# Routed feed-forward by halves of the batch, with tiles loaded by SyncE at row numbers from a table

**Profiler page.** One profiled execution on the slowest core, in us unless ns is written; L12 is line 12 of the kernel. 1 busy time (PEld: TensorE's weight loads), 2 busy tenths in 40 slices (PEclk: granted clock), 3 DMA queues, 4 the chain that ended last, 5 costly groups with the idle time before them and its releaser, 6 DMA issues.

```text
span 3684.4 us, 61178 instructions
## 1 busy us (share of the span) xinstructions
PE 2950.5 (80%) x20957; PEld 1996.0 (54%) x20957; DVE 2446.3 (66%) x6063; ACT 1604.1 (44%) x5581; POOL 956.2 (26%) x1063
## 2 busy tenths in 40 slices
PE   3679989999899999978999999999999995688100
PEld 2445555555555555545666666666666664566000
DVE  3557777777777777755777677777776775766333
ACT  2346666565656666642333333333333331577000
POOL 0000000000000000002333333333333332566677
PEclk9878888888888888888999899999999996899555
DMA  7100000000000000004444444545444442465565
GB/s 182 39 23 23 24 24 23 24 23 23 24 26 28 26 24 23 20 23 127 139 143 138 136 142 145 150 141 151 147 146 131 144 134 88 134 181 180 162 167 163
DMA packets 241955, 349.18 MB, mean 95 GB/s; under 512 B 40156, under 2 KB 202520, under 8 KB 237424
## 3 DMA queue, kind: packets, MB, share of 16 engines
q1 hardware_dynamic: 199151, 263.87, 23.9%
q0 software_dynamic: 39360, 79.55, 7.9%
q10 hardware_dynamic: 3136, 1.84, 0.2%
HBM read 189.13 MB, written 155.96 MB: 94 GB/s over the span
## 4 chain that ended last, share of the span: by engine, by line
PE 20%; DMA 11%; POOL 9%; issue 7%; DVE 5%; ACT 1%; SPq 0%; DVEq 0%; POOLq 0%
PE wide L1857 10%; POOL arena L784 5%; DMA expert_queries<-arena 3%; POOL arena L752 3%; DMA arena<-routed_rows,rowi 3%; DMA arena<-expert_queries,qidx 2%; DMA arena<-h_rows 2%; PE wide L1904 2%; PE wide L1893 1%; PE bank_p L1864 1%; POOL arena L774 1%; PE bank_c L1864 1%; DVE arena L1317 1%; PE bank_h L2015 1%; DVE stA L1430 1%
## 5 line engine op out<-in xcount | busy, mean ns | idle before, releaser
L860 ACT ACTIVATE arena<-arena 128x165 f32<-128x165 f32 x1536 | 645.7, 424 | 186.4 <-DVE arena L1223 186.4
L1217 DVE TENSOR_TENSOR arena<-wide,decay 128x990 f32<-128x990 f32 x256 | 302.5, 1182 | 228.8 <-PE wide L1711 228.5
L703 POOL COPY arena<-arena 128x192 f32<-128x192 f32 x128 | 40.8, 349 | 1316.6 <-DVE arena L1239 1316.6
L1857 PE MATMUL wide<-ow,arena 128*110 128x256 f32 x1536 | 347.7, 387 | 3.2 <-DVEq L1422 3.2
L1857 PEld LDWEIGHTS wide<-ow,arena 128*110 128x110 f32 x1536 | 271.7, 179 | 77.8 <-issue 11.4
L1223 DVE TENSOR_REDUCE arena<-arena 128x6 f32<-128x990 f32 x256 | 300.0, 1172 | 0.1
L860 ACT ACTIVATION_READ_ACCUMULATOR arena<-arena 128x1 f32 x1536 | 291.0, 189 | 0.0
L752 POOL DMA_INDIRECT arena<-expert_queries,qidx x192 | 200.3, 1043 | 192.5 <-DMA expert_queries<-arena 144.7
L1711 PE MATMUL wide<-arena 32*128 32x165 f32 (+1 forms) x4096 | 228.6, 385 | 0.0
L1234 DVE COPY arena<-bank_h 128x384 f32<-128x384 f32 (+1 forms) x384 | 209.5, 546 | 8.1 <-PE bank_h L1731 8.1
L784 POOL DMA_INDIRECT arena<-expert_rows,ypos_u x192 | 197.4, 1028 | 67.1 <-issue 56.0
(11 more groups left out here) (270 smaller groups left out, 6473.0 us busy)
## 6 DMA issues: line engine op xcount, KB each, us to landing
expert_queries<-arena SPq DMA_DIRECT2D x96, 440.0 KB
masks<-onehot_rows SPq DMA_DIRECT2D x32, 1320.0 KB, 8.2
rel_span<-arena SPq DMA_DIRECT2D x64, 493.5 KB, 4.2
expert_rows<-arena SPq DMA_DIRECT2D x180, 128.0 KB
arena<-h_rows SPq DMA_DIRECT2D x64, 330.0 KB
h_rows<-arena SPq DMA_DIRECT2D x32, 330.0 KB
arena<-rel_span SPq DMA_DIRECT2D x128, 82.5 KB
resid_rows<-resid SPq DMA_DIRECT2D x32, 330.0 KB
```

The source lines that it names most:

```text
L860: last = nc.scalar.activation(row, row, ACT.Exp, bias=lmax[:, place, 3 * (j % 2) + s:3 * (j % 2) + s + 1], scale=1.0, accum_out=sums[:, s, ...
L1217: nc.vector.tensor_tensor(lsc[:, place].rearrange("p s (h k) -> p h s k", h=2), both, same, ALU.mult).then_inc(ls_taken, 1)
L1857: i = mm(ACC[j // 2][0:TT, (j % 2) * D:(j % 2 + 1) * D], lhs(j), rhs, start=seq_start and j != 1, stop=last_, skip_group_check=True)
```

**Old kernel.**

- time, median of 3 runs: 3685.07 us (3680.05 to 3689.31)
- time of the profiled execution: 3686.22 us
- its span: 3684.4 us
- PE busy: 2950.5 us (80%)
- VectorE (DVE) busy: 2446.3 us (66%)
- ScalarE (ACT) busy: 1604.1 us (44%)
- GpSimd (POOL) busy: 956.2 us (26%)
- tile stores, first to last issue: 3154.2 to 3419.4 us
- gathers of the combination, first to last issue: 3422.0 to 3676.6 us

**Computes.**

```python
h = _layernorm(h)                       # 64 x 165 x 256
x = res + _moa(...)                     # mixture of attention experts
res = x
xn = _layer_norm(x, ln2_w, ln2_b)
gates = _topk_gates(xn @ gate_w, 2)     # two of 16 experts for each row
hid = relu(einsum('bsd,edh->bseh', xn, w1) + b1)
out = einsum('bseh,ehd,bse->bsd', hid, w2, gates) + einsum('bse,ed->bsd', gates, b2)
return res + out                        # and the block's input is added to that
```

**Modification.** The batch is routed in two halves of 16 pairs, each with its own stretch per expert (`STRIDE` rows, with 128 rows of zeros ahead), its own table of 98 tiles and its own `expert_rows`. A tile is 128 consecutive rows that end on the count, so that a short one reaches back into rows ahead of it; SyncE reads the first row's number from the table and loads the tile with a plain DMA, into four buffers in place of three. The zero rows are written by one DMA ahead of the mixture. The first half's table is made on VectorE during the mixture's steps for the second half, the second half's during the first tiles. 38 of the 96 units of the combination are placed between the tiles of the second half, with three residual buffers in place of two; the other 58 follow the last tile. There are 196 tiles in place of 180.

```diff
...
-        tiles = (tokens * TOP + EF * (FT - 1)) // FT
-        routed_dram = nc.dram_tensor("routed_rows", [EF * tokens, D], U32)
-        expert_dram = nc.dram_tensor("expert_rows", [tiles * FT, D], F32)
+        STRIDE = FT + tokens // 2
+        TH = (tokens // 2 * TOP + EF * (FT - 1)) // FT
+        tiles = 2 * TH
+        routed_dram = nc.dram_tensor("routed_rows", [2 * EF * STRIDE, D], U32)
+        expert_dram = [nc.dram_tensor(f"expert_rows{h}", [TH * FT, D], F32) for h in range(2)]
...
-        xg = within("ffn", [128, 3, D])
+        xg = within("ffn", [128, 4, D])
...
             sp.wait_ge(h1_out, 16 * pairs)
 
-            sp.wait_ge(bias_zero, 1)
+            sp.wait_ge(zeroed, 8)
+            pads = bass.AP(routed_dram[:, :].tensor, 0, [[D, FT], [STRIDE * D, 2 * EF], [1, D]])
+            sp.dma_start(pads, bass.AP(zrow[:, :].tensor, zrow[:, :].offset, [list(zrow[:, :].ap[0]), [0, 2 * EF], [1, D]]).bitcast(U32)).then_inc(pads_out, 16)
             every_step(sp, mixture_step)
 
 
-            sp.wait_ge(place_ready, pairs)
+            sp.wait_ge(x2_ready, pairs)
             sp.dma_start(b2b, t["L0_ffn_ff_b2"].partition_broadcast(128)).then_inc(b2_in, 16)
-            sp.dma_start(tnum, t["tile_numbers"][:, 0:tiles]).then_inc(b2_in, 16)
-            sp.dma_start(pnum, t["row_numbers"]).then_inc(b2_in, 16)
+            sp.wait_ge(map_ready, 1)
+            sp.wait_ge(pads_out, 16)
+
+            def load_tile(k):
+                if k >= 4:
+                    sp.wait_ge(x_turned, k - 3)
+                if k == TH:
+                    sp.wait_ge(map_ready, 2)
+                    sp.wait_ge(routed, 16 * 6 * pairs)
+                r = sp.value_load(start_u[0:1, k:k + 1], min_val=0, max_val=2 * EF * STRIDE - FT)
+                sp.dma_start(xg[:, k % 4, :].bitcast(U32), routed_dram[bass.ds(r, FT), :]).then_inc(x_got[k % 4], 16)
+
+            def store_tile(k):
+                sp.wait_ge(y_ready, k + 1)
+                sp.dma_start(expert_dram[k // TH][k % TH * FT:(k % TH + 1) * FT, :], ysb[:, k % 3, :]).then_inc(y_out[k % 3], 16)
+
+            rows = out.rearrange("b s d -> (b s) d")
+
+            def load_residual(n):
+                if n >= 3:
+                    sp.wait_ge(finished, 16 * (n - 2))
+                sp.dma_start(rsd[:, n % 3], resid_dram[n * PAIR:(n + 1) * PAIR, :].rearrange("(c p) d -> p c d", p=TT)).then_inc(rsd_in[n % 3], 16)
+
+            def store_pair(n):
+                sp.wait_ge(summed, 3 * n + 3)
+                if n:
+                    sp.wait_ge(finished, 16 * n)
+                sp.dma_start(rows[n * PAIR:(n + 1) * PAIR, :].rearrange("(c p) d -> p c d", p=TT), rsd[:, n % 3]).then_inc(finished, 16)
+
+            for k in range(3):
+                load_tile(k)
+            stored_pairs = 0
             for k in range(tiles):
-                sp.wait_ge(y_ready, k + 1)
-                sp.dma_start(expert_dram[k * FT:(k + 1) * FT, :], ysb[:, k % 3, :]).then_inc(y_out[k % 3], 16)
-            sp.wait_ge(stored, 16 * pairs)
-            rows = out.rearrange("b s d -> (b s) d")
-            for n in range(pairs + 1):
-                if n < pairs:
-                    if n >= 2:
-                        sp.wait_ge(finished, 16 * (n - 1))
-                    sp.dma_start(rsd[:, n % 2], resid_dram[n * PAIR:(n + 1) * PAIR, :].rearrange("(c p) d -> p c d", p=TT)).then_inc(rsd_in[n % 2], 16)
-                if n:
-                    sp.wait_ge(summed, 3 * n)
-                    sp.dma_start(rows[(n - 1) * PAIR:n * PAIR, :].rearrange("(c p) d -> p c d", p=TT), rsd[:, (n - 1) % 2]).then_inc(finished, 16)
+                if k + 3 < tiles:
+                    load_tile(k + 3)
+                if k == 2:
+                    sp.wait_ge(stored, 16 * pairs)
+                if k == TH:
+                    for n in range(3):
+                        load_residual(n)
+                store_tile(k)
+                if k >= TH + 18 and (k - TH - 18) % 7 == 0:
+                    store_pair(stored_pairs)
+                    stored_pairs += 1
+                    load_residual(stored_pairs + 2)
+            for n in range(stored_pairs, pairs):
+                store_pair(n)
+                if n + 3 < pairs:
+                    load_residual(n + 3)
             sp.wait_ge(finished, 16 * pairs)
...
-            pool.wait_ge(routed, 16 * 6 * pairs)
-            pool.wait_ge(map_ready, 1)
-            for k in range(tiles):
-                if k >= 3:
-                    pool.wait_ge(x_turned, k - 2)
-                pool.indirect_dma_start(xg[:, k % 3, :].bitcast(U32), None, routed_dram[:, :],
-                                        bass.IndirectOffsetOnAxis(ap=rowi[:, k:k + 1], axis=0)).then_inc(x_got[k % 3], 16)
-            for b in range(3):
-                pool.wait_ge(y_out[b], 16 * ((tiles - b + 2) // 3))
-            pool.wait_ge(ypos_ready, 1)
             for u in range(3 * pairs):
                 n, j = divmod(u, 3)
+                if u % (3 * pairs // 2) == 0:
+                    h = 2 * u // (3 * pairs)
+                    pool.wait_ge(ypos_ready, h + 1)
+                    for b in range(3):
+                        pool.wait_ge(y_out[b], 16 * (((h + 1) * TH - b + 2) // 3))
                 if u >= 4:
                     pool.wait_ge(summed, u - 3)
                 for k in range(TOP):
-                    pool.indirect_dma_start(yg[:, u % 4, k, :], None, expert_dram[:, :],
+                    pool.indirect_dma_start(yg[:, u % 4, k, :], None, expert_dram[2 * n // pairs][:, :],
                                             bass.IndirectOffsetOnAxis(ap=ypos_u[:, 6 * n + 3 * k + j:6 * n + 3 * k + j + 1], axis=0)).then_inc(y_got[u % 4], 16)
...
+                if m == pairs // 2:
+                    link(nc.vector.tensor_copy(carryA[:], carry[:]))
+                    linked()
...
+                if k == pairs // 2 + 2:
+                    map_counts(0, carryA)
+                if pairs // 2 + 3 <= k < pairs // 2 + 11:
+                    for e in range(2 * (k - pairs // 2 - 3), min(2 * (k - pairs // 2 - 3) + 2, EF - 1)):
+                        map_expert(e)
+                if k == pairs // 2 + 11:
+                    map_tiles(0)
                 restart()
...
+            def map_counts(h, cr):
+
+                linked()
...
+            def map_expert(e):
+
+                linked()
+                link(nc.vector.tensor_scalar(past[:], tcap[:], upto[0:1, 0, e:e + 1], None, ALU.is_ge))
+                linked()
+                link(nc.vector.tensor_tensor(who[:], who[:], past[:], ALU.add))
+                link(nc.vector.scalar_tensor_tensor(out=start[:], in0=past[:], scalar=step_c[0:1, e:e + 1], in1=start[:], op0=ALU.mult, op1=ALU.add))
+
+            def map_tiles(h):
+
+                linked()
+                link(nc.vector.scalar_tensor_tensor(out=start[:], in0=tcap[:], scalar=float(FT), in1=start[:], op0=ALU.mult, op1=ALU.add))
+                link(nc.vector.tensor_copy(who_u[:, h * TH:(h + 1) * TH], who[:]))
+                linked()
+                nc.vector.tensor_copy(start_u[:, h * TH:(h + 1) * TH], start[:]).then_inc(map_ready, 1)
...
+            def expert_places(h, e):
+
+                mine = slice(h * pairs // 2, (h + 1) * pairs // 2)
+                linked()
+                link(nc.vector.tensor_scalar(hit[:], keep[:, mine, 1, :], float(e), moved[0:TT, h, e:e + 1], ALU.is_equal, ALU.mult))
+                linked()
+                link(nc.vector.tensor_tensor(ypos[:, mine], keep[:, mine, 2, :] if e == 0 else ypos[:, mine], hit[:], ALU.add))
+
+            def places_done(h):
+
+                linked()
+                per = pairs // 2 * TOP * 3
+                nc.vector.tensor_copy(ypos_u[:, h * per:(h + 1) * per], ypos[:, h * pairs // 2:(h + 1) * pairs // 2].rearrange("p n k -> p (n k)")).then_inc(ypos_ready, 1)
+
+            def combine(u):
+
+                n, j = divmod(u, 3)
+                dve.wait_ge(y_got[u % 4], 32 * (u // 4 + 1))
+                if j == 0:
+                    dve.wait_ge(rsd_in[n % 3], 16 * (n // 3 + 1))
+                row = rsd[:, n % 3, j, :]
+                link(nc.vector.scalar_tensor_tensor(out=row, in0=yg[:, u % 4, 0, :], scalar=keep[:, n, 0, j:j + 1], in1=row, op0=ALU.mult, op1=ALU.add))
+                linked()
+                nc.vector.scalar_tensor_tensor(out=row, in0=yg[:, u % 4, 1, :], scalar=keep[:, n, 0, 3 + j:4 + j], in1=row, op0=ALU.mult, op1=ALU.add).then_inc(summed, 1)
+
+            meant = {TH + 12 + (u * 9) // 4: u for u in range(38)}
+            combined = 0
             held = {}
+            dve.wait_ge(map_ready, 1)
             for k in range(tiles + 2):
+                if k == 2:
+                    dve.wait_ge(b2_in, 16)
+                if k == TH:
+                    dve.wait_ge(map_ready, 2)
...
-                if 8 <= k < 8 + EF:
-                    expert_places(k - 8)
+                if k == 6:
+                    map_counts(1, carry)
```

(136 more changed lines are left out.)

**Estimate beforehand.** Tiles were taken to be bound by SyncE's order, each load issued behind a store that waits for its tile's result. Sum: 224 - 112 - 30 + 23 = +105 us, so 3790 us, range 3650 to 3900.

**Effect.** Slower: a run takes 6.6% more time than it did.

The changed kernel takes 3925.43 us (median of 4 runs, 3914.23 to 3937.94) against 3682.89 us for the kernel before in the same comparison: ratio 1.0657 (95% interval 1.0620 to 1.0694), slower by some 242 us. The profiled execution took 3928.65 us, its span 3926.5 us.

A forecast was written before the change was run, and what follows sets the result against it.

The forecast's parts named there:

- the tiles' 2.5 us each: Tile stage: a cycle of two tiles takes 5.0 us, 2.5 per tile; 196 tiles take 490 instead of 266 us, +224.
- the lower clock: Tile stage: a lower clock under a starved PE could add to the forecast time; no size given.
- The table read: Tile stage, SyncE ahead of a load's issue: a table read of about 0.35 us in each cycle of two tiles.
- the bias add, put at 0.42: Tile stage: the bias add takes 0.42 us of each 5.0 us cycle of two tiles.
- the 2.3 us: Tile stage: a tile load's landing, about 2.3 us, taken from the last store (3419.4) to the first gather (3422.0).
- SyncE's waits for output stores: Second half of the tiles: these waits could add to the forecast time; no size given.
- The case for a gain: Tile stage: loads land early enough that tiles keep 1.48 us; saves about 115 us, 3570 us; chance of faster 0.20.
- The end: Combination after the tiles: 38 units run under second-half tiles, 4 more are prefetched; 42 x 2.67 = 112 us off.
- a gap made shorter by 30 us: Gap ahead of the tiles: the first map is made inside the mixture, an estimated 30 us saved.
- a mixture made longer by 23 us: Mixture: zero rows of 4.2 MB on SyncE's queue ahead of its loads add about 23 us at 180 GB/s.

**Why the prediction had the direction and missed the size.**

The prediction forecast a slowdown of 105 us, to 3790 us within 3650 to 3900; the change lost 242 us, to 3925.43 us. The mechanism was right: each tile load stood behind a store and had one round of TensorE to land. One term of the sum was mis-sized, the tiles' 2.5 us each: they took 3.29 us on average, because the lower clock and the combination placed among them had been put at nothing.

**Main cause: the load of a tile was issued behind the store of a tile not yet computed.** SyncE works in order, and it issued the load of tile k+4 behind the store of tile k, which waits for that tile's bias add. The load's buffer had long been free (9.5 us for one load followed through the trace, from the turn that emptied it, which ends at 3241.54 us, to the issue at 3251.07), yet the load had one round of TensorE to land. Of the 285 us from 3135 to 3420 SyncE waited 149.9 us for the bias add, and 2.9 us for a free buffer. With nothing changed but the order (the load of tile k+4 ahead of the store of tile k) the kernel took 3739.08 us for 3925.43, 186 of the 242 us, and its first half 1.81 us per tile for 2.94. With the residual loads moved two tiles off their pair's store as well it took 3702.34 us, 1.0036 times the kernel before (1.0017 to 1.0056). So the way of loading and the order are two things: the plain loads, in the same queue, were not what cost the time.

**The mis-sized term: 2.5 us per tile, 490 us for all.** The tiles took 644.0 us, so that the term came to +379 us where +224 was forecast. The 2.5 us was worked out for a full clock, and there the trace shows nearly that: 1.33 us of TensorE, 1.67 from the end of down to the start of the load's issue, 2.04 to its landing, 5.04 for two tiles. That it came so near is partly luck. The table read, put at 0.35 us, took 0.75 with the address, and the bias add, put at 0.42, took 0.59 from the end of down to the store's issue. The load, put at 0.32 of issue and 2.3 of landing, took 2.04 with its issue: the 2.3 us had been read from the last store to the first gather behind it, but that store had landed 1.68 us after its issue began, and the rest was GpSimd's way to the gather (start, length, what, in the kernel before):

```profile
3419.43 1.68 DMA expert_rows<-arena
```

Two things came on top of the 2.5 us. The prediction had named the lower clock and SyncE's waits for output stores as possible additions and put neither into the sum; what else the combination does to the tiles it had not named.

- The clock. TensorE was granted 0.70 and 0.62 of its clock in the two halves, and a round at the half clock takes 2.39 us for 1.33. From 2.50 to 2.94 us per tile is 43 us in each half. Kept busy with two matmuls per tile whose result is not used, TensorE was granted 0.99 in the first half and 0.88 in the second; the first half's tiles took 2.64 us, 29 us less, the second half 15 us less, and the kernel 3881.89 us in one run. So some 44 us of the loss, or more, come from the clock; what the added matmuls cost, and so the whole of the clock's part, is not shown. The Trainium skill, "TensorE: Matmul & The Clock Gate", Part 1, says that the default state is throttled and activity releases it, between 1.2 and 2.4 GHz; this trace agrees, with rounds of 2.39 and 1.33 us and the clock returning when idle time was filled.
- The combination between the tiles. The second half's tiles took 3.63 us, for 2.94 in the first: 68 us. With all of the combination behind the last tile they took 2.92, and the kernel 3970.53 us. Of SyncE's time 38.1 us went to 12 waits of a residual load for the output store just ahead of it; with those waits taken out the second half fell only to 3.45 us, 18 us in all, and the kernel to 3898.90 us. With the tile loads already issued early, the same move of the residual loads took 37 us off the second half (274.4 to 237.0). What the rest is made of (tile loads behind 330 KB transfers, GpSimd's gathers in the same DMA engines) no run separates.

**The range was too narrow on the slow side** for the same reason. Its upper end, 3900 us, is about what the same sum gives with every round at the half clock (3.05 us per tile by the cycle measured here, 598 us for all, 3898 us) and nothing for the combination. The profile before had shown a clock of 0.50 in the gap ahead of the tiles, where TensorE was busy 4.75 us of 50. The case for a gain was summed too high: 112 and 30 us saved and 23 added leave 119, and 16 more tiles at 1.48 us take 24 of them, which gives 95 us and 3590 us, not 115 and 3570.

**What was forecast rightly.** The end: 42 x 2.67 = 112 us off was forecast, and from the last store to the end it became 147.4 us for 265.0, 118 us less. The landing of a load came out shorter than forecast, 2.0 us at the median from the start of its issue (in the first half). The Trainium skill, "DMA: Bandwidth & Descriptors", section "Anatomy of one DMA — SWDGE (gpsimd) path", gives about 2.0 us of fixed cost, with the movement of the data on top, for DMAs from GpSimd; these loads are SyncE's, which that figure is not given for, and took 2.0 us with their 128 KB. The beginning: a gap made shorter by 30 us and a mixture made longer by 23 us were forecast. The last scatter of the mixture, before and after (duration min/median/max, first and last start):

```profile
L729 POOL DMA_INDIRECT routed_rows<-xnf,rows_u x192: 973/982/1532, 1781.1 to 3116.7; - x192
```

```profile
L769 POOL DMA_INDIRECT routed_rows<-xnf,rows_u x192: 974/986/1529, 1789.3 to 3137.2; - x192
```

The first tile store follows the last scatter by 37.5 us before and comes about 2 us ahead of it after, in the profiled executions of the change and of all five variants: the gap is some 40 us shorter. The mixture is longer, but by how much is not settled. The last scatter starts 20.5 us later in the change, 8.2 of them already at the first scatter; in the five variants told above, which alter nothing ahead of the tiles, it starts between 3123.1 and 3152.0 us, 6 to 35 us later than before, and the first scatter between 1789.9 and 1799.1. What the zero rows cost and what VectorE's work on the table costs was not tried apart.

**What the halves are worth without the fault.** With both orders mended the end is 152.5 us for 265.0, but the tile stage is 413.5 us for 265.2, and the sum is no gain (3702.34 us). The tiles are 196 for 180. The first half's take 1.80 us: a load still stands behind the store of the tile before, and in 120 us of that half TensorE's weight loads wait 57.0 us for tile loads; whether a still earlier issue would help no run shows. The second half's take 2.42, where tile loads land in 3.0 us. Placing the combination under tiles is not free: with the order as the change has it, it took 45 us off the whole (3970.53 to 3925.43; 30 us counted from the first tile store in the two traces), where 38 units at 2.67 us each are 101.

**What to carry to other kernels.**

On an engine that issues DMAs in order, a prefetch is as deep as the latest wait ahead of it in the program, not as the buffers: count, for each load, which result must exist before the engine comes to it, and how many rounds of work are left until it is needed. A load that has one round to land adds its whole landing to the cycle of two rounds. Here TensorE's granted clock then fell as well, from 1.00 to 0.70 and 0.62, so such a sum should also be made with rounds at the lower clock. Work moved under another stage is worth what it takes off the end less what it adds to that stage: here 38 units of 2.67 us, 101 us, saved 45 us or less. And what one wait costs depends on the others: taking the same 12 waits out was worth 18 us of the second half while the tile loads were late, and 37 us once they were early.

**What the hardware showed that was not expected.**

From the end of a store's issue to the issue of the next load SyncE spent about 0.75 us on a table read and an address (3250.32 to 3251.07 us in one round of the trace), more than twice VectorE's whole wait of about 0.35 us ahead of each weight copy, from which the prediction had taken its table read. And filling TensorE's idle time with half as many matmuls again made the kernel faster, by 44 us in one run; TensorE was then granted 0.99 of its clock in the first half of the tiles, for 0.70.
